# Norming one pair of rows ahead of each split piece, and a shorter zero product at the start

**Trace summary.** The page is one execution under the profiler, slowest core; times in us unless marked ns, Lnnn a source line. Parts: engine busy times, 40 slices in busy tenths (PEclk is TensorE's granted clock), DMA queues, the critical chain, the costliest instruction groups (busy, mean ns, idle before and its releaser), DMA issues.

```text
span 966.4 us, 14018 instructions
## 1 busy us (share of the span) xinstructions
PE 960.1 (99%) x5067; PEld 844.2 (87%) x5067; DVE 562.3 (58%) x1055; ACT 373.2 (39%) x600; POOL 381.3 (39%) x402
## 2 busy tenths in 40 slices
PE   9999999999999999999999999999999999999998
PEld 5888888888998888898989898898989899888888
DVE  5967666676557654445555555555555556555555
ACT  6743443435443433333333333333333343333332
POOL 0324334344307067706181725436180715323330
PEclk9999999999999999999999999999999999999999
DMA  9687977878732144432534556564533422222221
GB/s 337 205 244 227 278 246 242 267 231 251 216 115 66 34 131 147 137 67 71 93 90 85 154 96 188 93 176 102 94 83 76 115 40 72 68 65 66 66 66 39
DMA packets 161207, 131.34 MB, mean 136 GB/s; under 512 B 125456, under 2 KB 135952, under 8 KB 161136
## 3 DMA queue, kind: packets, MB, share of 16 engines
q1 hardware_dynamic: 150720, 99.61, 39.6%
q0 software_dynamic: 10416, 30.81, 9.0%
HBM read 92.11 MB, written 38.27 MB: 135 GB/s over the span
## 4 chain that ended last, share of the span: by engine, by line
PE 96%; ACT 2%; DVE 1%; DMA 1%; issue 0%; DVEq 0%
PE bank L1487 46%; PE bank L1394 21%; PE bank L1517 12%; PE bank L1526 11%; PE bank L1413 2%; PE bank L1387 1%; DMA adj_raw<-adj_in 1%; PE bank L1429 1%; PE bank L1450 1%; ACT xn_f L768 0%; ACT adj_h L785 0%; PE bank L1442 0%; PE bank L1443 0%; DVE g L1253 0%; ACT gT_h L881 0%
## 5 line engine op out<-in xcount | busy, mean ns | idle before, releaser
L1487 PE MATMUL bank<-xTc_h,W 128*128 128x512 f32 (+2 forms) x1440 | 438.5, 366 | 0.0
L1487 PEld LDWEIGHTS bank<-xTc_h,W 128*128 128x128 f32 x1440 | 266.9, 188 | 33.0
L1487 PE MATMUL bank<-xTc_l,W 128*128 128x512 f32 (+2 forms) x720 | 264.3, 367 | 0.0
L1253 DVE TENSOR_TENSOR g<-bank,sil 128x512 f32<-128x512 f32 (+2 forms) x186 | 116.1, 624 | 217.8 <-ACT sil L875 217.8
L875 ACT ACTIVATE sil<-bank 128x512 f32<-128x512 f32 (+2 forms) x186 | 101.5, 546 | 312.2 <-PE bank L1487 312.1
L1394 PE MATMUL bank<-adj_h,xn_hl 128*128 128x512 f32 (+1 forms) x664 | 201.2, 380 | 0.5 <-DVE adj_l L967 0.5
L1266 DVE TENSOR_TENSOR gT_l<-g,gT_h 128x512 fp32r<-128x512 f32 (+2 forms) x185 | 130.9, 707 | 92.0 <-ACT gT_h L881 92.0
L881 ACT ACTIVATE gT_h<-g 128x512 fp32r<-128x512 f32 (+2 forms) x185 | 107.5, 581 | 133.8 <-DVE g L1253 114.8
L1487 PEld LDWEIGHTS bank<-xTc_l,W 128*128 128x128 f32 x720 | 135.6, 188 | 14.9
L666 POOL TENSOR_SCALAR W<-raw_w 128x512 fp32r<-128x512 f32 x81 | 61.0, 753 | 215.4 <-PE bank L1517 161.7
L1394 PEld LDWEIGHTS bank<-adj_h,xn_hl 128*128 128x128 f32 x664 | 123.8, 188 | 21.7 <-DVE adj_l L967 1.0
(11 more groups left out here) (130 smaller groups left out, 848.1 us busy)
## 6 DMA issues: line engine op xcount, KB each, us to landing
adj_raw<-adj_in SPq DMA_DIRECT2D x65, 512.0 KB, 4.4
raw_w<-experts_in SPq DMA_DIRECT2D x30, 768.0 KB, 4.6
adj_raw<-adj_in SPq DMA_DIRECT2D x26, 384.0 KB, 4.4
sorted_dram<-zrow POOLq DMA_DIRECT2D x54, 128.0 KB, 4.3
sorted_dram<-zrow POOLq DMA_DIRECT2D x20, 256.0 KB, 4.7
xt<-sorted_dram SPq DMA_DIRECT2D x64, 64.0 KB, 2.4
y_dram<-y_ring SPq DMA_DIRECT2D x64, 64.0 KB, 2.0
xt<-sorted_dram SPq DMA_DIRECT2D x64, 48.0 KB, 4.3
```

Source lines behind the costliest of these rows:

```text
L1253: dve.tensor_tensor(g[b][:, 0:n * P], bank[2 * b + 1][:, 0:n * P], sil[b][:, 0:n * P], ALU.mult).then_inc(s_chunk_product, 1)
L1487: mm = pe.matmul(dst[:, 0:n * P], w, moving, start=(k == 0), stop=(k == 3 * DC - 1))
```

**Old kernel.**

| | before |
|---|---|
| median of 3 runs | 969.38 us (968.45 to 969.92) |
| profiled execution | 968.19 us, span 966.4 us |
| TensorE busy (matmul) | 960.1 us, 99% |
| VectorE busy | 562.3 us, 58% |
| ScalarE busy | 373.2 us, 39% |
| GpSimd busy | 381.3 us, 39% |

**Computes.**

```python
x = x + adj @ (layernorm(x) @ W_gnn) + bias      # x: 3327x256, adj: 3327x3327, float32
x = x + moe_ffn(layernorm(x))                    # 8 experts, 2 per row, and a shared expert
```

**Modification.** The third zero product covers 256 columns, the first two 512 as before. ScalarE's loop over chunk 0 now does the norm of pair u before the high halves of piece u-1, for u from 9, and the high halves of piece 12 follow the loop; VectorE's loop had this order already and is not changed. The rows of pairs 0 to 7, which chunk 0 uses plain, are needed split from chunk 1 on; `SPLIT_STEP` says at which step. It was 11 to 18 for pairs 0 to 7, and is 12 to 19.

```diff
-SPLIT_STEP = {u: PIECES - 2 + max(u, 2 * u - 1) - max(0, u - 1) for u in WHOLE}
+SPLIT_STEP = {u: PIECES - 1 + u for u in WHOLE}
...
-WARM = 3
+WARM = (WIDE, WIDE, HALF)
...
+            def high_piece(u):
+                for v in rows_split_at(u):
+                    high_xn(v)
+                high_adj(u)
+
             act.wait_ge(s_eps, 1)
             act.activation(small[:, 1:2], eps, ACT.Sqrt)
             for u in range(PIECES):
                 for v in deviations_at(u):
                     deviation(v)
                 norm(u)
-                if u not in WHOLE:
-                    for v in rows_split_at(u):
-                        high_xn(v)
-                    high_adj(u)
+                if u > len(WHOLE):
+                    high_piece(u - 1)
+            high_piece(PIECES - 1)
...
-            for _ in range(WARM):
-                pe.matmul(bank[7][:, :], zero[:, 0:P], zero, start=True, stop=True)
+            for cols in WARM:
+                pe.matmul(bank[7][:, 0:cols], zero[:, 0:P], zero[:, 0:cols], start=True, stop=True)
```

**Outcome.** About level: a run takes 0.37% more time than it did.

The kernel takes 973.08 us after the change (median of 6 runs, 972.05 to 973.54) against 969.34 us before (6 runs, 968.45 to 969.92). The ratio is 1.0037, with a 95% interval of 1.0025 to 1.0049: 3.7 us slower.

The account below looks back on a forecast made before the run. TensorE was taken as the bound, busy 960 of 966 us; chunk 0's turns add 3.7 us, piece 12 starts about 3.5 us later, and 969.4 + 3.5 = 972.9 us, range 971.2 to 976.0.

Parts of the forecast that it names:

- The turns: Chunk 0, split pieces from 8: ScalarE and VectorE alternate, about 4.7 us each for 2.59, two adding 4.2 us.
- The turn without statistics: Chunk 0, the next one after the two of 4.7 us: about 3.75 us for 3.1, adding 0.65 us.
- The last turn: End of chunk 0: about 1.15 us shorter, its norm already done and one old pair fewer split.
- The sum: Chunk 0's changes at the split pieces: +4.2, +0.65 and about -1.15 us, together +3.7 us.
- an earlier first load: Loading ahead of the split pieces: may return 0.2 us of the added 3.7 us.
- TensorE's stops: Chunk 0: the 0.5 us wait becomes about 0.4, 2.6 and 1.7 us before pieces 9, 10 and 11.
- The start: Kernel start: shorter zero product takes off about 0.88 us; up to 0.8 us of lead, which meets split pieces 8 to 12.
- the statistics would overtake: Chunk 0, VectorE: ScalarE not held up, 0.5 us stop removed, 968.5 us; within 0.2% 0.10, faster 0.05.
- The clock: TensorE's waits in chunk 0: if the clock falls there, 1 to 3 us come on top.

**Why the prediction was right, and where its terms were off.**

**The main cause.** The change is slower because the norm ahead, on ScalarE alone, makes ScalarE and VectorE wait for each other once per piece. The kernel with only this part took 974.15 us against 969.37; the changed kernel without this part took 969.01 us; and with this part kept, but VectorE's low halves put one step later, 967.21 us.

**The turns.** It was predicted that ScalarE's next deviation would wait for a variance that VectorE makes only behind the low half of the piece before, which itself waits for ScalarE. The trace shows ScalarE idle for 1.91 us and VectorE idle for 1.68 us in each such turn. A turn, from the high half of one adjacency piece to that of the next, was put at 4.7 us and took 4.51; the two full turns added 1.92 and 1.95 us, 3.9 where 4.2 was said.

**The turn without statistics.** Predicted 3.75 us for 3.1; it took 36.04 - 32.40 = 3.64 us, 0.55 us more than before.

**The last turn.** This is the term that was mis-sized. It goes from the high half of piece 11 to the end of the low half of piece 12, behind which VectorE has a memset. Before, it took 5.04 us, from 31.09 to 36.13. The rows of before, first ScalarE's high halves of pieces 10 and 11, then VectorE:

```profile
28.00 0.83 ACT L785 ACTIVATE adj_h<-adj_raw 128x768 fp32r<-128x768 f32 x1
...
31.09 0.83 ACT L785 ACTIVATE adj_h<-adj_raw 128x768 fp32r<-128x768 f32 x1
```

```profile
34.21 1.10 DVE L960 TENSOR_TENSOR xn_hl<-xn_f,xn_hl 128x512 fp32r<-128x512 f32 x1
35.23 3.17 DVE L967 TENSOR_TENSOR adj_l<-adj_raw,adj_h 128x768 fp32r<-128x768 f32 x2
36.13 0.07 DVE L1096 MEMSET before<- 128x8 f32 x1
```

It was to get 1.15 us shorter, since its norm is already done and one old pair fewer is split. It took 5.26 us (36.04 to 41.30), 0.22 longer. GpSimd splits the first layer's weights at that time and holds up VectorE's subtractions: two of them took 2.40 us where they take 1.29 us without GpSimd. With GpSimd's work let go two pieces earlier the last turn took 3.85 us, close to the 3.89 that the prediction's sum implies. The saving was there, and the work beside it took it. Before had the same disturbance, of a size that varies: a subtraction that takes 0.69 us alone took 1.10 us at 34.21 us, and in the kernel that differs from before only in the shorter zero product, one of 0.90 us took 1.93.

**The sum.** The turns were to add 3.7 us, and an earlier first load might return 0.2. In this pair of traces they added 4.6 us (1.92 + 1.95 + 0.55 + 0.22). No load came earlier for the change: the high half of piece 8, which waits for its load, began at 23.38 us and not at 22.85. Over the seven kernels traced it began between 22.85 and 23.51 us, in no order that follows the edits, and the profile of before has the earliest. The two together make the 5.2 us by which piece 12 started later in this pair. The medians differ by 3.7 us, and 3.5 was predicted (972.9 us for 973.08). That the number came this close is in part luck: the last turn was mis-sized by 1.4 us, and the profile from which the terms were read is of an execution 1.2 us under its median, with an early load and a short last turn. The kernel with only the shorter zero product was profiled at 969.47 us, near the median of before. Against that trace, piece 12 of the changed kernel starts 3.96 us later (41.41 against 37.45) and the span is 4.1 us longer, which is nearer to the 3.7 us of the medians. It is one trace, so this suggests where the difference lies and does not prove it.

**TensorE's stops.** Predicted 0.4, 2.6 and 1.7 us before pieces 9, 10 and 11; measured 0.30, 2.12 and 1.57 us. A fourth, 0.86 us before piece 12, was not named; it comes from the long last turn. That nothing behind would absorb the delay held: piece 12 was 5.18 us late, the span 5.3.

**The start.** Up to 0.8 us of lead was expected from the half zero product, to be lost at the split pieces. TensorE's real products began 0.52 us earlier, at 6.08 us, but the plain pieces ended at 27.39 us as before (27.40): VectorE got the second pair of rows 0.46 us later in this execution, and TensorE had to wait for it around 9 us. Nor is the 0.52 us shown to be the shorter product's, as a kernel with the old three zero products began at 5.88 us. Alone the shorter product gave 969.44 us against 969.37: no gain that can be measured.

**The rivals.** That the statistics would overtake could not happen with VectorE's order unchanged, and did not; the kernel in which VectorE's order was changed to that end is the fast one, at 967.21 us.

**The clock.** That the clock might fall in the stops was put at 1 to 3 us on top; no row stood behind that size. In the profiled execution of the change the granted clock stayed at 1.00 through all four stops. With the norm ahead alone it fell to 0.50 from 35.5 to 42.3 us, and that kernel's median is 974.15 us. The timed runs of the change say more: four of the six had a mean granted clock of 0.998, and took 972.05 to 973.24 us; the two at 1.000 took 973.29 and 973.54 us. So a lower clock came in most runs and added nothing that can be seen. In the kernel with only the shorter zero product, which has one stop in place of four, the two runs at 0.998 took 971.18 and 971.27 us and the nine at 1.000 at most 969.65. An explanation that the traces suggest and do not prove is that a slower TensorE among stops uses up time in which it would have waited: with the norm ahead alone the stop before piece 12 was gone. It need not come out even: with GpSimd's work let go earlier, the clock fell for 6.8 us after a stop of 2.95 us, and piece 12 started about 2 us after its low half was there.
**Still open.** The kernel with VectorE moved along is 2.2 us faster than before, more than the 0.50 us stop that the profile of before shows. Between these two profiles the spans differ by 1.1 us: the stop is gone, and with no stop left TensorE's first real product at 5.92 us instead of 6.60 counts too. The rest lies in the 1.2 us by which the profile of before is under its median. The kernel with only the shorter zero product, whose ScalarE order is that of before, had a stop of 1.56 us at the same place, so that stop varies between executions; how long it is on the mean was not measured.

**What to carry to other kernels.**

When one of two engines that exchange results is moved one step ahead, write both programs side by side and follow each wait once round: if A's new first instruction needs what B makes behind something that waits for A, they take turns, and each step costs the way round through both engines (4.51 us) instead of the work of one of them (2.59 us). Move the partner by the same step. An idle gap that the move fills (here ScalarE's 1.67 us wait for a load) is paid once, and a loop of dependences is paid at every step.

**What the runs showed of the hardware.**

**VectorE beside GpSimd.** One subtraction of 128x512 with both inputs in SBUF takes 0.69 us on VectorE. In the changed kernel it took 1.79 us while GpSimd ran a subtraction of the same kind:

```profile
38.67 1.79 DVE L964 TENSOR_TENSOR xn_hl<-xn_f,xn_hl 128x512 fp32r<-128x512 f32 x1
```

```profile
38.17 1.74 POOL L651 TENSOR_TENSOR w_gnn_l<-w_gnn_raw,w_gnn_h 128x512 fp32r<-128x512 f32 x1
```

With GpSimd's work moved away it took 0.69 us at the same place, and a 128x2 instruction at the new place went from 0.16 to 0.97 us and ended when GpSimd's subtraction did, at 31.78 us. Which of the two is held up differs: in the profile of before, VectorE's subtraction of piece 12 ran beside GpSimd's and lost nothing (0.90 us to the memset behind it, 0.91 where GpSimd was idle), while GpSimd's is given as 1.98 us, and as 1.30 in the kernel with its work moved. The Trainium skill (SBUF — State Buffer, "Who interferes with whom") says that a VectorE instruction with two SBUF inputs contends with a GpSimd instruction that reads SBUF; the traces agree, with 1.1 us lost for this pair. Under-used engines are not free neighbours: GpSimd is busy for 39% of this kernel.

**The first products.** The same three zero products took 5.29 us in the profile of before and 4.48 us in that of the kernel with the norm ahead alone, though the granted clock is given as 1.00 in both. Each product is two instructions in the trace. In both kernels the longest took 1.22 us; the shortest took 0.86 us in the one and 0.59 us in the other. So the moment at which products get fast differs between executions. The Trainium skill (TensorE: Matmul & The Clock Gate, "What's actually happening") says that the point at which the clock rises varies from run to run. Whether that is what differs here is not shown, as the granted clock reads 1.00 from the first product on; the first real product started at 6.60 and at 5.88 us behind the same zero products. A difference of 0.7 us at the start of one pair of traces is therefore no evidence for a change there.
